# Windowed attention, pairs of heads: another order of the same operations on TensorE, ScalarE and VectorE

### What is the reference?

```python
q = im2cswin(conv2d(q, w_q5, b_q5, pad=2, groups=DIM) + cape)
k = im2cswin(conv2d(k, w_k5, b_k5, pad=2, groups=DIM) + cape)
vw = im2cswin(v)
q = q * SCALE
attn = jnp.einsum('whqd,whkd->whqk', q, k)   # 512 windows, 4 heads, 256 tokens
attn = jax.nn.softmax(attn, axis=-1)
out = jnp.einsum('whqk,whkd->whqd', attn, vw)
```

### What does the change do?

The order of calls in a window changes on three engines. TensorE issues two scores in a row, then the product with v, then two turnings of probabilities, then the turning back. ScalarE and VectorE have their calls written out in a new order. The operations, their shapes and the tiles are the same.

```diff
--- before.py
+++ after.py
@@ -992,23 +992,26 @@
                 m.then_inc(backed, 1)
 
             def window(n, p, first, ahead):
-                for u in range(4):
-                    if u < 2:
-                        score(n, u + 2, p)
-                    elif ahead >= 1:
-                        score(n + 1, u - 2, 1 - p)
-                    turn_probs(n, u)
-                    if u == 0 and not first:
+
+
+                for two in range(2):
+                    for u in range(2):
+                        if two == 0:
+                            score(n, u + 2, p)
+                        elif ahead >= 1:
+                            score(n + 1, u, 1 - p)
+                    if two == 1:
+                        weigh(n, 0, p)
+                    elif not first:
                         weigh(n - 1, 1, 1 - p)
-                    if u == 1:
-                        if not first:
-                            turn_back(n - 1, 1)
-                        if ahead >= 2:
-                            turn(n + 2, p)
-                    if u == 2:
-                        weigh(n, 0, p)
-                    if u == 3:
+                    for u in range(2):
+                        turn_probs(n, 2 * two + u)
+                    if two == 1:
                         turn_back(n, 0)
+                    elif not first:
+                        turn_back(n - 1, 1)
+                    if two == 0 and ahead >= 2:
+                        turn(n + 2, p)
 
             pe.wait_ge(id_landed, 16)
             pe.sem_inc(probs_turned, 4)
@@ -1061,21 +1064,22 @@
                                    bias=nmax[:, h, b:b + 1]).then_inc(expd, 1)
 
             def window(n, p, ahead, first=False):
-                for h in range(HEADS):
-                    if h == 1 and not first:
-                        take_out(n * 2 - 1)
-                    if h == 3:
-                        take_out(n * 2)
-                    if h == 2 and ahead >= 2:
-                        upper_q(n + 2, p)
-                    if h % 2:
-                        take_probs(n, h)
-                    if h < 2:
-                        exps(n, h + 2)
-                    elif ahead >= 1:
-                        exps(n + 1, h - 2)
-                    if h >= 2 and ahead >= 2:
-                        upper_k(n + 2, p, h - 2)
+                exps(n, 2)
+                if not first:
+                    take_out(n * 2 - 1)
+                exps(n, 3)
+                take_probs(n, 1)
+                if ahead >= 2:
+                    upper_q(n + 2, p)
+                    upper_k(n + 2, p, 0)
+                if ahead >= 1:
+                    exps(n + 1, 0)
+                take_out(n * 2)
+                if ahead >= 1:
+                    exps(n + 1, 1)
+                take_probs(n, 3)
+                if ahead >= 2:
+                    upper_k(n + 2, p, 1)
 
             for n in range(2):
                 upper_q(n, n)
@@ -1142,25 +1146,25 @@
                 for w in range(2 * HW):
                     n, p = i * 16 + w, w % 2
                     end = last and w + 1 == 2 * HW
-                    for h in range(HEADS):
-                        if h < 2:
-                            rowmax(n, h + 2)
-                        elif not end:
-                            rowmax(n + 1, h - 2)
-                        if h % 2 == 0:
-                            take_probs(n, h)
-                        if h == 0 and not end:
-                            for e in range(2):
-                                lower_k(n + 1, 1 - p, e)
-                        if h == 2 and not (first and w == 0):
-                            scale(n - 1, 1 - p)
-                        if h == 2 and not (last and w + 2 >= 2 * HW):
-                            lower_q(n + 2, p)
-
-                        if h == 3 and w >= HW + 2:
-                            statistics(i, 0, w - HW - 2)
-                        elif h == 3 and 2 <= w < HW and not first:
-                            statistics(i - 1, 1, w - 2)
+                    if not end:
+                        lower_k(n + 1, 1 - p, 0)
+                    rowmax(n, 2)
+                    rowmax(n, 3)
+                    if not end:
+                        lower_k(n + 1, 1 - p, 1)
+                    take_probs(n, 0)
+                    if w >= HW + 2:
+                        statistics(i, 0, w - HW - 2)
+                    elif 2 <= w < HW and not first:
+                        statistics(i - 1, 1, w - 2)
+                    if not end:
+                        rowmax(n + 1, 0)
+                        rowmax(n + 1, 1)
+                    if not (first and w == 0):
+                        scale(n - 1, 1 - p)
+                    take_probs(n, 2)
+                    if not (last and w + 2 >= 2 * HW):
+                        lower_q(n + 2, p)
 
             dve.sem_inc(probs_sb[0], 1)
             dve.sem_inc(probs_sb[1], 1)
```

### Where does the old version spend its time?

How to read it: one execution, slowest core, us unless ns; L and a number is a source line. 1 busy time by engine, 2 the same in 40 slices (tenths; PEclk the granted TensorE clock), 3 DMA queues, 4 the chain that set the end, 5 groups by cost and what they waited for, 6 DMA issues and landing times. The chain is left out here.

```text
span 13429.0 us, 232158 instructions
## 1 busy us (share of the span) xinstructions
PE 13023.9 (97%) x75776; PEld 10983.4 (82%) x75776; DVE 11216.5 (84%) x14353; ACT 8242.4 (61%) x10958; POOL 4845.7 (36%) x4380
## 2 busy tenths in 40 slices
PE   6999899999998999999999999699999999999999
PEld 5999877777776777777777777489999999999999
DVE  5777577777776888888888888799999999999999
ACT  4888644444444777777777777555555555555555
POOL 0000122222223666666666666433333333333332
PEclk9999999999999999999999999899999999999999
DMA  5999888888886555555555555354445444444443
GB/s 163 281 281 281 269 281 280 277 281 279 282 281 204 139 136 139 137 140 137 140 142 142 142 142 142 93 137 127 113 128 129 129 114 127 127 125 119 129 128 87
DMA packets 1788986, 2327.31 MB, mean 173 GB/s; under 512 B 43521, under 2 KB 1544897, under 8 KB 1739073
## 3 DMA queue, kind: packets, MB, share of 16 engines
q1 hardware_dynamic: 1702658, 1839.83, 45.0%
q0 software_dynamic: 86016, 484.84, 16.2%
HBM read 1507.09 MB, written 817.40 MB: 173 GB/s over the span
## 5 line engine op out<-in xcount | busy, mean ns | idle before, releaser
L77 PE MATMUL e_ps<-e_xh,e_th 128*128 128x480 f32 (+7 forms) x8640 | 2947.0, 341 | 70.6 <-DVE e_xl L1453 69.5
L79 PE MATMUL e_ps<-e_xh,e_tl 128*128 128x480 f32 (+7 forms) x8640 | 2954.9, 342 | 0.0
L78 PE MATMUL e_ps<-e_xl,e_th 128*128 128x480 f32 (+7 forms) x8640 | 2947.9, 341 | 0.0
L1100 DVE TENSOR_REDUCE c_nmax<-c_ps_s 128x2 f32<-128x512 f32 x2048 | 1406.4, 687 | 759.0 <-PE c_ps_s L955 708.3
L1060 ACT ACTIVATE c_prob<-c_ps_s,c_nmax 128x256 f32<-128x256 f32 x4096 | 1713.9, 471 | 407.6 <-DVE c_nmax L1100 379.1
L1391 POOL TENSOR_TENSOR e_g<-e_t 128x3777 f32<-128x3777 f32 x192 | 1246.0, 6490 | 1431.8 <-DVE e_xl L1453 1409.0
L77 PEld LDWEIGHTS e_ps<-e_xh,e_th 128*128 128x128 f32 x8640 | 1621.6, 188 | 158.6 <-DVE e_xl L1453 74.5
L78 PEld LDWEIGHTS e_ps<-e_xl,e_th 128*128 128x128 f32 x8640 | 1623.7, 188 | 86.5
L79 PEld LDWEIGHTS e_ps<-e_xh,e_tl 128*128 128x128 f32 x8640 | 1622.1, 188 | 80.5
L1423 ACT ACTIVATE e_th<-e_g 128x1920 fp32r<-128x1920 f32 x384 | 1581.9, 4120 | 6.2 <-PE e_ps L79 2.6
L1450 DVE TENSOR_TENSOR e_tl<-e_g,e_th 128x1920 fp32r<-128x1920 f32 x384 | 1524.2, 3969 | 6.7 <-ACT e_th L1423 3.5
(11 more groups left out here) (151 smaller groups left out, 27527.5 us busy)
## 6 DMA issues: line engine op xcount, KB each, us to landing
e_t<-kpad POOLq DMA_DIRECT2D x384, 944.8 KB, 10.5
b_t<-in_w POOLq DMA_DIRECT2D x1152, 96.0 KB, 6.0
q<-a_tok SPq DMA_DIRECT2D x32, 3072.0 KB, 17.9
k<-a_tok SPq DMA_DIRECT2D x64, 1536.0 KB, 9.8
v<-a_tok SPq DMA_DIRECT2D x32, 3072.0 KB, 18.5
b_raw_v<-v SPq DMA_DIRECT2D x24, 4096.0 KB, 30.2
b_raw_q<-q SPq DMA_DIRECT2D x24, 4096.0 KB, 18.4
b_raw_k<-k SPq DMA_DIRECT2D x24, 4096.0 KB, 31.9
```

Source lines behind the costliest of these rows:

```text
L77: pe.matmul(out, w_hi, x_hi, start=start, stop=False)
L78: pe.matmul(out, w_hi, x_lo, start=False, stop=False)
L79: return pe.matmul(out, w_lo, x_hi, start=False, stop=stop)
L1100: dve.tensor_reduce(nmax[:, h, :], ps_s[:, h % 2, :].rearrange("p (b t) -> p b t", b=2), AX.X, ALU.max, negate=True).then_inc(maxed, 1)
```

### How fast was the old version?

| what | value |
|---|---|
| median of 3 runs | 13,441.97 us |
| profiled execution, its own time | 13,430.67 us |
| its span | 13,429.0 us |
| granted TensorE clock, mean | 0.991 |
| settled attention, 5,500 to 6,500 us: TensorE matmul busy | 992.77 us |
| the same stretch: weight loads busy | 721.53 us |
| the same stretch: VectorE busy | 821.47 us |
| the same stretch: ScalarE busy | 759.30 us |
| the same stretch: GpSimd busy | 608.52 us |
| the same stretch: granted clock | 1.00 |

### What did the forecast say?

The prediction took a loop of about 8.35 us through unit 2's row maximum and VectorE's work to bound each attention window; 0.18 us less in 512 windows saves 92 us, giving 13,350 us, range 13,180 to 13,540.

### Faster or slower?

The edit cost 0.99% of the run time.

The changed kernel takes 13,572.17 us (median of 4 runs, 13,570.36 to 13,576.75) against 13,441.87 us, a ratio of 1.0099 with a 95% interval of 1.0083 to 1.0115: 130 us, or about 1%, slower.

What follows compares the result with a forecast made beforehand.

Steps and rivals of the forecast that it cites:

- It adds and removes no operation, so the sum is one of order: Attention stage only: the change reorders the same operations, in windows of 8.53 us, 512 of them about 4,367 us.
- 0.18 times 512 is 92 us: Attention stage: a window falls from 8.53 to 8.35 us, and 512 windows save 92 us, or 0.7%.
- The other stages: Stages outside attention: claimed to stay as they were.
- A window falls from 8.53 to 8.35 us: Attention window: one loop through unit 2's row maximum is longest, 4.1 to 4.2 us plus 4.2 us, about 8.35 us.
- The chain through row maximum, exponentials, copy out, turning back, turning and score: First part of the window's longest loop, from unit 2's row maximum to unit 0's: 4.1 to 4.2 us.
- VectorE's run to the next maximum: Rest of that loop: two maxima, scaling, a take of probabilities, lowering of q and k, without pause, 4.2 us.
- TensorE's own work of 8.2 us lies just below: Attention window: TensorE's old window less the waits seen is about 8.2 us, just below the 8.35 us loop.
- The alternative that the prediction named, 13,270 us: Attention windows: if both loops overlap better, TensorE's 8.2 us a window would give 13,270 us.
- The slow way: 8.8 us a window, 13,580 us: Attention: scores fill both banks, row maxima are held, turning back waits for copy out; slower by over 0.2% had chance 0.27.

### Why was the prediction wrong?

The prediction was 13,350 us, faster; the kernel took 13,572 us, 130 us slower than before. The main cause is outside the window that the prediction analysed. VectorE's program repeats a body of 16 windows, one image, and at each of the 29 turns from the body's end to its start the engine now stands idle for 8.03 us instead of 1.20 us. The change moved the statistics of an image's window 15 from the end of the loop's body to half a window earlier. When done, they let SyncE store them and start its next loads of q and k, so these loads now run when VectorE needs the code of the loop's start, and that code comes by DMA too. With the loads held until VectorE was past the turn, and every compute engine's program unchanged, the gap was 1.94 us and the kernel took 13,339.7 us instead of 13,572 us. In the old kernel, the move of the statistics alone opened the gap to 8.43 us and cost 196 us. In the changed kernel with only window 15's statistics put back at the window's end, the gap was 1.15 us and the kernel took 13,364.44 us.

That a packet of the instruction queue begins 1.9 to 2.3 us before VectorE goes on, at every one of the 29 turns in the kernel before and in the changed one, is in the traces. In the changed kernel it begins 4.9 to 8.0 us after VectorE's last work, and the gaps of 7.0 to 10.0 us are as long as that delay and about 2 us more. That this packet is VectorE's isn't written in the trace; it rests on this match and on the experiments. The Trainium skill ("Runtime: NRT & Kernel Launch", Instruction fetch mechanics) says that a taken branch whose target lies outside the two pages that the engine holds forces a DMA fetch of the target page before execution can go on. The trace agrees: 29 gaps for the 29 back edges of a loop of 30 images, 1.2 us where the fetch met idle DMA engines, 7.0 to 10.0 us beside the loads.

Point by point:

- *"It adds and removes no operation, so the sum is one of order"* was right, but the order was read only within a window. **The step that failed is the sum itself, "0.18 times 512 is 92 us": it put the turn of VectorE's loop at nothing, and it measured 8.34 us more at each of 29 turns, 242 us.** The other stages did stay (the attention stage has 139 of the 139.7 us). Every window was taken as an ordinary one. The turn, 1.2 us of "issue" ahead of a row maximum and already in the rows shown of before as 9.5 us in 1,000, was left out of the new window's 8.35 us, while the old window's 8.53 us is a mean that holds it (8.43 us in an ordinary window, 9.84 us in one with a turn). And the diff's move of the statistics, for which SyncE waits at the end of an image, wasn't followed to the loads behind that wait.
- *A window falls from 8.53 to 8.35 us.* The direction was right and the gain mis-sized: like for like, ordinary windows went from 8.43 to 8.22 us, 0.21 us, where 8.43 to 8.35 us would have been 0.08 us. The chain through row maximum, exponentials, copy out, turning back, turning and score was put at 4.1 to 4.2 us and took 4.08 us in the window looked at. VectorE's run to the next maximum was put at 4.2 us without a pause and took 4.18 us, with a wait of 0.29 us for turned probabilities in it and instructions that overlap a little, so part of the match is luck. The forecast of 8.35 us thus was 0.09 us too long in the window looked at (8.26 us).
- *TensorE's own work of 8.2 us lies just below.* The ordinary window of 8.22 us came down to about that; that TensorE is what sets it wasn't tested. The alternative that the prediction named, 13,270 us, charges nothing extra for the turns. With the loads held a window with a turn took 10.20 us and an ordinary one 8.21 us, 58 us for 29 turns, which is most of the way to the 13,339.7 us measured. That this lies near the predicted 13,350 us is luck as well: the forecast had the ordinary window too long and the turns at nothing.
- *The slow way: 8.8 us a window, 13,580 us.* The number came close, 8.85 us in the mean between 5,500 and 8,500 us, but by luck, for the cause was another. The turning back did wait for the copy out, 53.5 us in 1,000 us, yet in 7 waits at the turns of the loop and not in every window. Something like the forecast mechanism does exist: with all statistics moved to the end of the window, VectorE reaches the row maxima late, the turning back waits 0.74 us for the copy out in one half of the window looked at, windows with statistics take 8.90 to 9.07 us, and the kernel took 13,597 us.

What adds up to the result: 482 ordinary windows shorter by 0.214 us give 103 us; 29 windows with a turn, longer by 8.34 us, cost 242 us. Of these 8.34 us, 6.83 us are the longer gap of VectorE. The other 1.5 us are what follows. Behind one gap the granted clock was 0.55 for 8.57 us, against 1.00 in the kernel before, and a row maximum there waited 2.87 us for its score, against 0.42 us in an ordinary window. How much of the 1.5 us the clock alone makes wasn't measured apart.

### What carries over to other kernels?

When calls are moved within a loop, look at the turn of the loop by itself, and follow each moved call to the DMAs that it releases: a load that starts a few us ahead of a long loop's back edge can cost far more than the reordering gains (8 us a turn here). Read waits by count and longest, not by sum or by the mean of an iteration: the changed kernel's 53.8 us of 7 waits looked smaller than the 77.5 us of 117 waits beside it, and was where the loss began. The cure was cheap: to hold the loads, or to leave the statistics of one window in sixteen where they were, turned 130 us of loss into 91 to 102 us of gain.

### What did the runs show of the hardware?

A back edge of VectorE's loop over 16 unrolled windows cost 1.14 to 1.26 us of idle time on average while statistics of about 1 us ran out ahead of it and no loads were yet in flight, and 1.94 us where the lowering of q (0.68 us) was the last work and the loads were held. So part of the fetch hides behind work already queued: in the kernel before, the packet began 0.69 us ahead of the end of the statistics. Beside the loads (q and k, 1,536 KB each, and the first of v behind them) the same back edge cost 7.0 to 10.0 us in the changed kernel, and 7.6 to 10.1 us in the old one with its statistics early. With or without loads VectorE went on 1.9 to 2.3 us after its packet began, so the delay lies ahead of the packet's start; what holds it back there, these runs don't show.

After TensorE's matmuls had stood still for 8.24 us, the granted clock was 0.55 over the 8.57 us from VectorE's restart, near the lower of the two levels (1.2 of 2.4 GHz). A turn with 1.2 us of idle time on VectorE, in the kernel before, left it at 1.00.
